# Full attention with q and k in two float16 parts on the halves of TensorE's rows, and a new order of its matmuls

## The diff under test

q and k are split into two float16 parts: three stacked products of parts, 48 rows, and two rows for the negative maximum against 32768. The heads of a pair lie on rows 0 to 49 and 64 to 113. The weights for q and k are scaled by powers of two found from their norms (a new step `norm` at the start), and the exponential takes its scale from a register. The two matmuls of a maximum are now those of two heads with one quarter of the keys each, in place of one head with two quarters. A key tile's matmuls come in a new order, the weighing lags by two key tiles instead of one, and the loops over iterations on TensorE and GpSimd are unrolled. In the local stage the third part (one copy on ScalarE and one subtraction on VectorE for each of 4 pieces of a chunk) is gone; a tile of 64 KB a partition holds what had shared room with q and k, and buffers of the final stage no longer share it.

```diff
-PARTS = 3
+PARTS = 2
-Q_STACK = [0, 0, 0, 1, 1, 2]
-K_STACK = [0, 1, 2, 0, 1, 0]
-KROWS = 6 * HD
+Q_STACK = [0, 0, 1]
+K_STACK = [0, 1, 0]
+KROWS = len(Q_STACK) * HD
+SROWS = KROWS + PARTS
+HALF_ROWS = P // 2
+PAIRS = GRP // 2
...
+def negative_maxima(dve, A, mx, step, taken):
+    nm, nmp = A["nm"][:, :].rearrange("p (t m) -> p t m", t=2), A["nmp"]
+    dve.tensor_reduce(nm, mx[:, :, :, :], AX_X, ALU.max, negate=True).then_inc(step, 1)
+    dve.wait_ge(step, taken + 1)
+    dve.tensor_scalar(nmp[:, 0, :, 0, :], nm, 1.0 / UNIT, None, ALU.mult).then_inc(step, 1)
+    dve.wait_ge(step, taken + 2)
+    dve.scalar_tensor_tensor(out=nmp[:, 0, :, 1, :], in0=nm, scalar=1.0 / UNIT, in1=nmp[:, 0, :, 0, :],
+                             op0=ALU.mult, op1=ALU.subtract).then_inc(step, 1)
...
-                elif what == "rest":
-                    act.wait_ge(rope_rest, j * 4 + i + 1)
-                    act.copy(parts(j, i)[:, 1, :], rope_q[:, i % 2, :]).then_inc(rope_low, 1)
...
                 elif what == "rest":
                     dve.wait_ge(rope_high, j * 4 + i + 1)
-                    dve.tensor_tensor(rope_q[:, i % 2, :], rope_q[:, i % 2, :], parts(j, i)[:, 0, :], ALU.subtract).then_inc(rope_rest, 1)
-                elif what == "last":
-                    dve.wait_ge(rope_low, j * 4 + i + 1)
-                    dve.tensor_tensor(parts(j, i)[:, 2, :], rope_q[:, i % 2, :], parts(j, i)[:, 1, :],
+                    dve.tensor_tensor(parts(j, i)[:, 1, :], rope_q[:, i % 2, :], parts(j, i)[:, 0, :],
                                       ALU.subtract).then_inc(qparts_ready, 1)
...
+                elif what == "norm":
...
+                    dve.wait_ge(bound_sb, 1)
...
+                    dve.reciprocal(escale[:, :], both[:, :]).then_inc(factor_step, 1)
+                    for m in range(2):
+                        columns = wqkv_b[:, :, m * C:(m + 1) * C]
+                        dve.tensor_scalar(columns, columns, factor[:, m:m + 1], None, ALU.mult).then_inc(scaled, 1)
...
-            def max_unit(u, taken, nq, nslot):
...
-                j, qt, half = unit_place(u)
-                for kc in range(2):
-                    c0 = (2 * half + kc) * CH
-                    mm = pe.matmul(ps_m[:, u % 2, kc * CH:(kc + 1) * CH],
-                                   qs[0:KROWS, bass.ds(nq, 1), j, qt * P:(qt + 1) * P].rearrange("p a t -> p (a t)"),
-                                   ks[0:KROWS, bass.ds(nslot, 1), j, c0:c0 + CH].rearrange("p a t -> p (a t)"),
-                                   start=True, stop=True)
+            def max_unit(u, taken, q, slot):
+                pe.wait_ge(m_read, taken - 1)
+                pair, tile, quarter = unit_place(u)
+                for t in range(2):
+                    rows = half(t, 0, KROWS)
+                    mm = pe.matmul(ps_m[:, u % 2, t, :], qs[rows, q, pair, tile * P:(tile + 1) * P],
+                                   ks[rows, slot, pair, quarter * CH:(quarter + 1) * CH], start=True, stop=True)
                 mm.then_inc(m_ps, 1)
...
             def score(x, n, q, slot):
...
-                pe.matmul(ps_s[:, op % SB, :],
-                          ks[0:KROWS + PARTS, bass.ds(slot, 1), j, kt * P:(kt + 1) * P].rearrange("p a t -> p (a t)"),
-                          qs[0:KROWS + PARTS, bass.ds(q, 1), j, :].rearrange("p a t -> p (a t)"),
+                rows = half(j % 2, 0, SROWS)
+                pe.matmul(ps_s[:, op % SB, :], ks[rows, slot, j // 2, kt * P:(kt + 1) * P], qs[rows, q, j // 2, :],
                           start=True, stop=True).then_inc(s_ps, 1)
...
-                    for j in range(GRP):
-                        score(x, GRP * kt + j, q, slot)
-                        if sets and sets[ahead] and j in FILL_AFTER:
-                            e = PER_TILE * kt + FILL_AFTER.index(j)
-                            max_unit((CARRY + e) % MAXU, x * MAXU + (CARRY + e), *sets[ahead])
-                        if sets and GRP * kt + j + 1 == ROWS_AT:
-                            bank_free(x, ROWS_AT)
-                            max_rows(x, ROWS_AT % SB)
...
-                    weigh((kt - 1) % KT, (x - 1) * SCORES + GRP * kt)
+                    tile_max(x, PER_TILE * kt)
+                    score(x, GRP * kt, q, slot)
+                    score(x, GRP * kt + 1, q, slot)
+                    if GRP * kt + 2 == ROWS_AT and x < ITERS:
+                        bank_free(x, ROWS_AT)
+                        max_rows(x, ROWS_AT % SB)
+                    if y * KT + kt >= LAG:
+                        weigh((y * KT + kt - LAG) // KT, (kt - LAG) % KT)
+                    score(x, GRP * kt + 2, q, slot)
+                    tile_max(x, PER_TILE * kt + 1)
+                    score(x, GRP * kt + 3, q, slot)
...
-                        act.activation(pr[:, kt % 4, j, :], ps_s[:, op % SB, :], ACT.Exp, scale=HD ** -0.5).then_inc(p_ready, 1)
-                        if n == 4 and not first:
+                        act.activation(pr[:, kt % 4, j, :], ps_s[:, op % SB, :], ACT.Exp, scale=exp_scale).then_inc(p_ready, 1)
+                        if n == 5 and not first:
                             take_output(y - 1)
```

More of the change, by code:

```diff
@@ L13 @@
 F32 = mybir.dt.float32
-BF16 = mybir.dt.bfloat16
+F16 = mybir.dt.float16
+U32 = mybir.dt.uint32
 ALU = mybir.AluOpType
@@ L214 @@
     (472.359, "t_inverse", 1), (473.667, "t_normalise", 1), (489.239, "rotate", 0), (490.047, "rotate", 1),
[L215 to L220, removed]
+    (501.718, "rest", 0), (502.152, "rest", 1), (521.315, "ahead_rows", 1), (528.639, "rotate", 2),
+    (535.93, "rotate", 3), (549.018, "rest", 2), (567.516, "rest", 3)]
+ONCE = {"norm": 0, "fold_load": 0, "fold": 0, "fold_out": 0, "gain": 0, "ahead_load": NG - 1, "ahead_q": NG - 1, "ahead": NG - 1, "ahead_rows": NG - 1}
 PIECES = 4
@@ new lines, in local_stage @@
+        nrm = sb("nrm", [P, 2], F32)
+        bound = sb("bound", [P, 2], F32)
+        factor = sb("factor", [P, 2], F32)
+        both = sb("factors", [P, 1], F32)
+        vb = sb("vb", [P, TILES, H, SLOT], F32)
+        ks, qs, mx0, mx1, nm, nmp, nmt, identb, escale = (
+            A[n] for n in ("ks", "qs", "mx0", "mx1", "nm", "nmp", "nmt", "identb", "escale"))
+        fold_room = ks[:, 0, :, :].rearrange("p a t -> p (a t)").bitcast(F32)
+        vr = ks[:, 1:HG, :, :].rearrange("p g a t -> p (g a t)").bitcast(F32).rearrange("p (k n) -> p k n", k=VRING)
@@ new lines, in local_stage @@
+        qT = qs[:, 0:2, :, :].rearrange("p n a t -> p (n a t)").bitcast(F32).rearrange("p (k n) -> p k n", k=KC)
+        q_room = qs[:, 2:, :, :].rearrange("p n a t -> p (n a t)").bitcast(F32)
+        kT = q_room[:, 0:4864].rearrange("p (k n) -> p k n", k=KC)
+        v64 = q_room[:, 4864:6912].rearrange("p (k c n) -> p k c n", k=TILES, c=KC)
+        room = sb("room", [P, 16384], F32)
+        rope_a = room[:, 0:512]
+        rope_b = room[:, 512:1024]
+        prod_d = room[:, 1024:4096].rearrange("p (k n) -> p k n", k=RING)
@@ L576, in ahead_load @@
             def ahead_load(n):
[L577 to L581, removed]
+                t, i = n % 2, n // 2
+                rows = slice(HALF_ROWS * t + HD * i, HALF_ROWS * t + HD * (i + 1))
+                pool.dma_start(ks[rows, 0, :, :], D["k_d"][K_STACK[i], :, t:GRP:2, CH:CH + T]).then_inc(ahead_ld, 16)
             def ahead_q(n):
@@ L624, in ahead @@
             def ahead(u):
-                x, head, tile, kc = ahead_place(u)
+                x, t, m, kc = ahead_place(u)
+                pair, tile = m // TILES, m % TILES
+                rows = slice(HALF_ROWS * t, HALF_ROWS * t + KROWS)
                 if u == 0:
@@ L631, in ahead @@
                 need(pe, ahead_read, u - 2)
-                pe.matmul(PS[:, AHEAD_BANKS[u % 3], :], qs[0:KROWS, x, head, tile * P:(tile + 1) * P],
-                          ks[0:KROWS, 0, head, kc * CH:(kc + 1) * CH], start=True, stop=True).then_inc(ahead_ps, 1)
+                pe.matmul(PS[:, AHEAD_BANKS[u % 3], :], qs[rows, x, pair, tile * P:(tile + 1) * P],
+                          ks[rows, 0, pair, kc * CH:(kc + 1) * CH], start=True, stop=True).then_inc(ahead_ps, 1)
             def products(j, s):
@@ L672, in step @@
                 elif what == "ahead_rows":
-                    pe.wait_ge(nm_step, 5)
+                    pe.wait_ge(nm_step, 3)
                     pe.wait_ge(ahead_read, AHEAD_MAX)
-                    pe.transpose(PS[:, SC_BANK, 0:P // 2].bitcast(BF16), nmp[:, :, :].rearrange("p s n -> p (s n)"), identb[:, :]).then_inc(nmt_ps, 1)
+                    pe.transpose(PS[:, SC_BANK, 0:P // 2].bitcast(F16), nmp[:, :, :, :, :].rearrange("p z t a m -> p (z t a m)"), identb[:, :]).then_inc(nmt_ps, 1)
+                elif what == "norm":
+                    pe.wait_ge(nrm_sb, 2)
+                    pe.matmul(PS[:, L_BANK, 0:2], ones[:, :], nrm[:, :], start=True, stop=True).then_inc(nrm_ps, 1)
                 elif what == "h_mean":
@@ L795, in step @@
```

(120 more changed lines are left out.)

262 lines of the change are left out of this document (107 added, 155 removed).

## The program it belongs to

```python
x = x + attn_a(layernorm(x), ...)      # 44 offsets back in time
x = x + ffn(layernorm(x), ...)         # 8 groups of 512 tokens

def attn_b(x, Wqkv, Wo):               # on layernorm(x), added to x
    qkv = (x @ Wqkv).reshape(b, l, 3, H, DH)
    q, k, v = (qkv[:, :, 0], qkv[:, :, 1], qkv[:, :, 2])
    q = q * cos + rotate_half(q) * sin
    k = k * cos + rotate_half(k) * sin
    scores = jnp.einsum('bqhd,bkhd->bhqk', q, k) * DH ** (-0.5)
    attn = jax.nn.softmax(scores, axis=-1)
    out = jnp.einsum('bhqk,bkhd->bqhd', attn, v)
    return out.reshape(b, l, d) @ Wo

x = x + ffn(layernorm(x), ...)
```

## Where the time went without the edit

| | |
|---|---|
| time, median of 3 runs (lowest, highest) | 2386.79 us (2386.57, 2387.79) |
| span of the profiled execution | 2386.1 us |
| TensorE matmul busy (PE) | 2279.3 us, 96% |
| VectorE busy (DVE) | 1923.3 us, 81% |
| ScalarE busy (ACT) | 1562.7 us, 65% |
| GpSimd busy (POOL) | 778.6 us, 33% |
| mean granted TensorE clock | 0.981 of full speed |
| same, from 1500 to 2000 us | 1.00 |

### One profiled run, no edit

How to read it: one execution, slowest core, us unless ns; L and a number is a source line. 1 busy time by engine, 2 the same in 40 slices (tenths; PEclk the granted TensorE clock), 3 DMA queues, 4 the chain that set the end, 5 groups by cost and what they waited for, 6 DMA issues and landing times. The chain is left out here.

```text
span 2386.1 us, 48158 instructions
## 1 busy us (share of the span) xinstructions
PE 2279.3 (96%) x14400; PEld 858.3 (36%) x14400; DVE 1923.3 (81%) x2283; ACT 1562.7 (65%) x3606; POOL 778.6 (33%) x1019
## 2 busy tenths in 40 slices
PE   7899999999978699999999999999999999999988
PEld 5344545545434222333333333333333333333233
DVE  4787998999868588888888888888888888888546
ACT  0356666766633277777777777777777777777831
POOL 2699999999941142020020020020000000051200
PEclk9999999999988699999999999999999999999999
DMA  8365666675674295040050050050000000030221
GB/s 283 105 144 120 151 143 166 145 174 122 156 158 104 81 108 72 18 60 3 12 66 3 12 65 4 11 64 5 6 17 5 3 20 4 4 111 25 75 94 53
DMA packets 235187, 177.17 MB, mean 74 GB/s; under 512 B 153286, under 2 KB 204822, under 8 KB 235078
## 3 DMA queue, kind: packets, MB, share of 16 engines
q1 hardware_dynamic: 199132, 113.20, 20.2%
q0 software_dynamic: 16480, 43.52, 11.5%
q10 hardware_dynamic: 19472, 19.12, 2.5%
HBM read 110.29 MB, written 48.31 MB: 66 GB/s over the span
## 5 line engine op out<-in xcount | busy, mean ns | idle before, releaser
L1359 ACT ACTIVATE pr<-ps_s 128x512 f32<-128x512 f32 x2048 | 1114.3, 598 | 333.3 <-PE ps_s L1286 309.1
L1373 DVE TENSOR_REDUCE mx<-ps_m 128x1 f32<-128x1024 f32 x980 | 1154.2, 1219 | 218.5 <-PE ps_m L1257 212.4
L1286 PE MATMUL ps_s<-qs,ks 99*128 (+1 forms) x2048 | 701.9, 382 | 22.2 <-SPq L1158 12.9
L1257 PE MATMUL ps_m<-ks,qs 96*128 (+1 forms) x1960 | 585.9, 379 | 0.3 <-issue 0.2
L1295 PE MATMUL ps_o<-pr,vg 128*32 128x512 f32 x4096 | 545.5, 605 | 0.2
L557 POOL TENSOR_TENSOR qs<-ks 128x512 f32<-128x512 f32 x336 | 420.0, 1283 | 71.3 <-ACT ks L807 51.2
L1286 PEld LDWEIGHTS ps_s<-qs,ks 99*128 (+1 forms) x2048 | 195.5, 96 | 655.1 <-issue 425.6
L1200 POOL DMA_DIRECT2D vg<-vb_d x24 | 19.7, 820 | 1152.1 <-PE ps_o L1295 1075.8
L1257 PEld LDWEIGHTS ps_m<-ks,qs 96*128 (+1 forms) x1960 | 190.0, 98 | 173.7 <-issue 10.2
L882 DVE TENSOR_TENSOR ks<-PSa,ks 128x512 f32<-128x512 f32 x368 | 234.2, 678 | 13.5 <-PE PSa L648 11.6
L648 PE MATMUL PSa<-ks,sj 128*32 128x512 f32 x736 | 195.1, 603 | 9.4 <-POOL qs L557 4.8
(11 more groups left out here) (190 smaller groups left out, 2005.9 us busy)
## 6 DMA issues: line engine op xcount, KB each, us to landing
qs<-skew SPq DMA_DIRECT2D x128, 208.0 KB, 4.2
ks<-k_d POOLq DMA_DIRECT2D x48, 256.0 KB, 9.2
qs<-q_d POOLq DMA_DIRECT2D x180, 64.0 KB, 9.0
skew<-attn SPq DMA_DIRECT2D x64, 164.0 KB, 4.3
tail_room<-in_W SPq DMA_DIRECT2D x32, 256.0 KB, 3.4
tail_room<-in_W2T SPq DMA_DIRECT2D x32, 256.0 KB, 4.3
vb_d<-vb SPq DMA_DIRECT2D x8, 1024.0 KB, 6.2
qs<-ks SPq DMA_DIRECT2D x26, 256.0 KB, 6.4
```

The lines of the kernel that those rows point to most:

```text
L1257: mm = pe.matmul(ps_m[:, u % 2, kc * CH:(kc + 1) * CH], qs[0:KROWS, bass.ds(nq, 1), j, qt * P:(qt + 1) * P].rearrange("p a t -> p (a t)"), ...
L1286: pe.matmul(ps_s[:, op % SB, :], ks[0:KROWS + PARTS, bass.ds(slot, 1), j, kt * P:(kt + 1) * P].rearrange("p a t -> p (a t)"), qs[0:KROWS + ...
L1359: act.activation(pr[:, kt % 4, j, :], ps_s[:, op % SB, :], ACT.Exp, scale=HD ** -0.5).then_inc(p_ready, 1)
L1373: dve.tensor_reduce(mx[:, j * TILES + qt, half:half + 1], ps_m[:, u % 2, :], AX_X, ALU.max).then_inc(m_read, 1)
```

## A guess before measuring

TensorE was taken to bound the kernel at 2.83 us a key tile. Saving 140 us over 32 iterations of the full attention and 3 us in the local stage gave 2386.8 - 140 - 3 = about 2244 us, range 2205 to 2325 us.

## Measured

The kernel now needs 7.1% less time.

| | before | after |
|---|---|---|
| time, median (lowest, highest) | 2386.68 us (2380.55, 2387.79) | 2216.14 us (2204.41, 2230.95) |
| span of the profiled execution | 2386.1 us | 2202.6 us |
| first exponential of the full attention starts | 827.6 us | 826.9 us |
| last exponential starts | 2285.9 us | 2103.8 us |
| from there to the end | 100.2 us | 98.8 us |

The ratio after to before is 0.9288, with a 95% interval from 0.9241 to 0.9335; 2244 us was predicted. Between the two traces, 181.4 of the 183.5 us lie between the first and the last exponential; the local stage gave 0.7 us and the final stage 1.4 us.

The account below looks back on a forecast made before the run.

Parts of the forecast that it names:

- TensorE bounds the kernel before, at 2.83 us a key tile, and matmuls on opposite halves of the rows run at once: Full attention: eight matmuls take 1.84 us, the weighing 0.99 us, without gap; VectorE and ScalarE wait; opposite halves may overlap.
- Five matmul times of eight remain, 2.14 us a key tile with the weighing: TensorE, full attention: with halves at once, matmuls take 1.15 us and the weighing 0.99 us a key tile.
- TensorE then falls under VectorE, which sets the pace at 2.44 us a key tile: Full attention: VectorE's two reductions a key tile become the limit; 32 reductions take 39.0 us an iteration.
- A reduction costs 1219 ns and an exponential 598 ns: Full attention, per key tile: two reductions take 2.44 us on VectorE, four exponentials 2.39 us on ScalarE.
- 41.3 us an iteration, of which 1 us for splitting the maxima and 1.3 us allowed for waits: Full attention: 39.0 us of reductions plus these two; 4.4 us saved an iteration, 140 us over 32.
- The local stage gains 3 us: Local stage: dropping the third part, 25 us of VectorE, counts 5 us, less 2 us for the norm chain.
- If the halves did not overlap: about 2380 us: Full attention case: TensorE stays near 2.83 us a key tile and the time near 2380 us; no separate chance given.
- a slower exponential: 2412 us: ScalarE, full attention: register scale adds 0.13 us an exponential, 46.6 us an iteration; chance of any slower kernel 0.08.

## Review

### Why the prediction was right, and which step of it failed

The time was forecast at 2244 us in a range from 2205 to 2325 us, and it is 2216.1 us. In what follows an iteration is one of 32 in the full attention; it has 16 key tiles, and a key tile is four scores, four exponentials, two maxima (two matmuls and one reduction each) and one weighing of the values.

**TensorE bounds the kernel before, at 2.83 us a key tile, and matmuls on opposite halves of the rows run at once.** Right, and this is the main cause of the outcome. With every score and maximum matmul put over the full height, and the float16 parts, order, unrolled loops and register scale kept, a key tile went back to 2.84 us, an iteration to 46.1 us and the time to 2428.4 us, of which 23 to 32 us are loads of zeros that only this kernel needs; with the halves it is 2.39 us, 39.9 us and 2216.1 us. The Trainium skill, page "TensorE: Matmul & The Clock Gate", section "Part 3: Packing small matmuls — row/col tiling", says that matmuls on distinct row groups run concurrently and start about 4 ns apart. The trace agrees: a score and a matmul of a maximum start 0.01 us apart, where each start was 0.21 to 0.23 us after the last.

**Five matmul times of eight remain, 2.14 us a key tile with the weighing.** Only two pairs were counted, scores 0 and 1 and the two matmuls of one maximum. The trace has four: score 2 also starts with a matmul of the maximum behind it, and the other matmul of that maximum with score 3. Four times 0.23 us and 0.99 us would be 1.91 us, an estimate. The difference did not reach the time, as the key tile's 2.39 us are set by another path, the loop of the next paragraph.

**TensorE then falls under VectorE, which sets the pace at 2.44 us a key tile.** This step failed. With each reduction cut to half its columns the key tile stayed at 2.39 us, VectorE idled 178 of 400 us for TensorE, and the kernel took 2194.8 us. The prediction named the three banks of scores among the waits and allowed 1.3 us an iteration for all of them, but did not follow them around. What sets the pace is a loop through TensorE and ScalarE: an exponential (0.60 us) frees one of the three score banks, the score that waited for it takes 0.36 us until the weighing behind it can start, the weighing takes 1.00 us, and the next exponential starts 0.43 us after the score behind that; 2.39 us in all. With the weighing halved the iteration fell from 39.9 to 37.7 us where the clock was full, VectorE was busy 39.4 of 40 us, and the kernel took 2174.7 us: only then was VectorE the limit. The last iteration of the kernel before, which has no reductions, already showed the loop at 2.39 us in its timeline.

**A reduction costs 1219 ns and an exponential 598 ns.** These were durations of single records, used as the pace. Back to back, reductions start 1.13 us apart and four exponentials fit in 2.06 us, so VectorE needs about 2.26 us a key tile, not 2.44 us, and ScalarE 2.06 us, not 2.39 us. The forecast of 2.44 us lay beside the true 2.39 us by luck, from another cause.

**41.3 us an iteration, of which 1 us for splitting the maxima and 1.3 us allowed for waits.** Measured 39.9 us: 16 key tiles of 2.39 us are 38.2 us, and 1.7 us are left for the hand-over and the disturbed key tiles. The 1.4 us too much are some 43 us over 32 iterations: 0.8 us in the key tiles (39.0 us of reductions were counted, 38.2 us is the loop) and 0.6 us in what was allowed beside them. The stage gave 181 us where 140 us were forecast.

**The local stage gains 3 us.** Nothing shows. 28 subtractions of 887 ns and as many copies went, and the first exponential starts at 826.9 us instead of 827.6 us, but at 829.1 to 835.7 us in five other traces with the same local stage. Whether that work was off the path that ended last, or the new norm chain took back what it gave, no run separates. The final stage, left out of the sum, gave 1.4 us.

**The median against the trace.** The two traces differ by 183.5 us, the medians by 170.5 us. Two of the four executions of the change took 2225 and 2231 us, with mean granted clocks of 0.959 and 0.957 where those at 2204 and 2207 us had 0.974 and 0.973. In a second trace of the change, of 2229.1 us, the iterations are as long, and the clock is at its lower level, 1.2 GHz, from about 2060 to 2130 us, in the last iteration. That costs 26 us there; that the two longer executions of the first set lost it in the same place is argued from their clocks, not seen.

**If the halves did not overlap: about 2380 us; a slower exponential: 2412 us.** Exponentials are 602 ns after and 598 ns before, so the register scale costs nothing that shows. The 2412 us also took durations for the pace. With nothing able to overlap the kernel ended at 2428.4 us; without its loads of zeros it would be near 2396 to 2405 us, an estimate, and between first and last exponential it took 1468.3 us where the kernel before took 1458.3 us.

The prediction gave the new matmul order and the longer lag no share, and they earn none. With the order and lag of before kept on the halves, the kernel took 2186.0 us, ratio to before 0.9155 (0.9121 to 0.9188), where the change had 0.9288 (0.9241 to 0.9335) and, measured again, 0.9342 (0.9306 to 0.9378). Iterations are 39.2 instead of 39.9 us, some 24 us over 32; in its trace the clock of the last iteration stayed at 1.00. Whether the old order keeps the clock there in general, or only did so in its four executions (mean clocks 0.970 to 0.976), was not settled.

### What to carry to other kernels

Where a contraction fits in half the rows (here 48 and 50), put independent matmuls on the two halves: a pair takes the time of one, and in this kernel the two did not even have to be neighbours in program order. Then price the new pace by the distance between starts, not by the duration of records, and follow each in-order engine through the buffers once around: exponential, freed bank, score, weighing, score. In a stretch where the bottleneck's other work is missing (here the last iteration) such a loop can be read from the trace of the kernel before.

### What the runs showed of the hardware

With its scores and maxima on one half of the rows TensorE stayed at its lower clock, though it never rested. With all score and maximum matmuls on rows 0 to 63 TensorE was busy for 500.00 of 500 us and the granted clock was 0.50, 1.2 GHz; over the full height, or on both halves, it was 1.00 with 495.22 and 471.45 us busy. An iteration took 64 x 500 / 370 = 86 us instead of 39.9 us, and the kernel 3657.0 us. Fewer rows without the second half made the kernel half as slow again as the one before; both halves together are what makes them pay. The Trainium skill, page "TensorE: Matmul & The Clock Gate", section "What's actually happening", ties the clock to how busy TensorE has been recently. That does not agree with this run if busy means having no gaps between matmuls, and the measurement decides.

The clock is also the risk of a TensorE with air in it. With the weighing halved, TensorE was busy 31.2 of 40 us where the clock was full, the mean granted clock over the run was 0.931 against 0.974 and 0.956 in the two traces of the change, and a part of what the shorter loop gave was lost.
